# A recommendation tower: each load of 125 partitions as one of 112 and one of 13

## The diff under test

Each of the ten table loads, one transfer into 125 partitions, becomes two transfers on the same queue: partitions 0 to 111 and partitions 112 to 124. Both count on the table's semaphore, and ScalarE waits for 32 in place of 16.

```diff
 SEL_P = SEL_ROWS // SEL_K
+SEL_P16 = SEL_P // 16 * 16
...
+            def load_table(f):
+
+                sp.dma_start(raw(f)[0:SEL_P16], tables_selected[f, 0:SEL_P16]).then_inc(table_in[f], 16)
+                sp.dma_start(raw(f)[SEL_P16:], tables_selected[f, SEL_P16:]).then_inc(table_in[f], 16)
+
             sp.dma_start(row_no[:, :], row_numbers).then_inc(row_no_in, 16)
-            sp.dma_start(raw(0), tables_selected[0]).then_inc(table_in[0], 16)
+            load_table(0)
             load_id_row(0, 0, 0)
             load_id_row(0, 0, 1)
-            sp.dma_start(raw(1), tables_selected[1]).then_inc(table_in[1], 16)
+            load_table(1)
...
                 load_id_row(0, 0, f)
                 if f >= RAW_SLOTS:
                     sp.wait_ge(table_ready, f - RAW_SLOTS + 1)
-                sp.dma_start(raw(f), tables_selected[f]).then_inc(table_in[f], 16)
+                load_table(f)
...
             for f in range(N_SEL):
-                act.wait_ge(table_in[f], 16)
+                act.wait_ge(table_in[f], 32)
```

## What the kernel has to compute

```python
e = jnp.stack([tbl_0[ids[:, 0]], ..., tbl_31[ids[:, 31]]], axis=1)   # 2048 x 32 x 128
dots = jnp.einsum('bfd,bgd->bfg', e, e)
z = dots[:, iu, ju]                                  # 496 pairs, k=1
h = jnp.concatenate([z, dense_ctx], axis=1)          # 512
h = jnp.maximum(h @ W_top1 + b_top1, 0.0)            # 512
h = jnp.maximum(h @ W_top2 + b_top2, 0.0)            # 256
y = h @ W_top3
```

## Where the time went without the edit

| | |
|---|---|
| time, median of 3 runs | 483.03 us (482.62 to 486.81) |
| profiled execution, its span | 482.2 us |
| TensorE matmul busy | 391.0 us (81%) |
| VectorE busy | 240.1 us (50%) |
| ScalarE busy | 150.2 us (31%) |
| GpSimd busy | 335.4 us (70%), 352 gathers of 952 ns |
| GpSimd's idle time before gathers, issue | 103.9 us, 341 times, longest 0.3 us |
| GpSimd's idle time before gathers, waiting for TensorE's turns | 15.1 us, 10 times, longest 12.4 us |
| ScalarE idle until a table had landed | 47.3 us, 10 times |
| DMA rate over the span | 87 GB/s |

### Profiler output for the unedited kernel

One profiled execution on the slowest core, in us unless ns is written; L12 is line 12 of the kernel. 1 busy time (PEld: TensorE's weight loads), 2 busy tenths in 40 slices (PEclk: granted clock), 3 DMA queues, 4 the chain that ended last, 5 costly groups with the idle time before them and its releaser, 6 DMA issues.

```text
span 482.2 us, 16007 instructions
## 1 busy us (share of the span) xinstructions
PE 391.0 (81%) x6624; PEld 362.7 (75%) x6624; DVE 240.1 (50%) x698; ACT 150.2 (31%) x315; POOL 335.4 (70%) x356
## 2 busy tenths in 40 slices
PE   0555669899989898968969898969879798967846
PEld 0554569797979797957969797959879697956836
DVE  1467479556555555635535655535645555411010
ACT  1032223242424243322404332413414232321411
POOL 5777707777777777777777777777777777777700
PEclk9857559899999999989979999989979999988988
DMA  6555843333333323233323333333323332222200
GB/s 139 157 170 175 222 118 89 90 74 91 79 89 76 91 72 90 74 81 79 81 70 83 80 82 86 76 89 77 77 67 87 75 89 63 56 57 53 56 9 0
DMA packets 30470, 41.81 MB, mean 87 GB/s; under 512 B 11986, under 2 KB 23010, under 8 KB 30404
## 3 DMA queue, kind: packets, MB, share of 16 engines
q0 software_dynamic: 11264, 23.09, 19.4%
q1 hardware_dynamic: 16804, 17.52, 13.9%
q10 hardware_dynamic: 2336, 0.19, 0.4%
HBM read 40.76 MB, written 0.01 MB: 85 GB/s over the span
## 4 chain that ended last, share of the span: by engine, by line
PE 59%; issue 12%; DMA 11%; POOL 9%; DVE 6%; ACT 2%; SPq 1%; POOLq 0%; DVEq 0%; ACTq 0%
PE sel_ps L279 26%; DMA rows_T<-tables_selected 11%; PE x_ps L311 10%; PE gram_ps L293 10%; POOL gathered L240 9%; PE rows_ps L264 6%; PE x_ps L320 5%; DVE onehot L500 3%; DVE pairs L508 2%; PE x_ps L327 1%; PE x_ps L302 1%; ACT table_hi L453 1%; DVE pairs L513 1%; DMA gathered<-table,tile_ids 1%; SPq L193 0%
## 5 line engine op out<-in xcount | busy, mean ns | idle before, releaser
L240 POOL DMA_INDIRECT gathered<-table,tile_ids x352 | 335.2, 952 | 122.2 <-issue 103.9
L500 DVE TENSOR_SCALAR onehot<-id_rows,row_no 128x256 fp32r<-128x256 int32 x640 | 198.8, 379 | 94.3 <-PE sel_ps L279 92.7
L279 PE MATMUL sel_ps<-onehot,table_hi 125*128 125x256 f32 x640 | 182.6, 317 | 38.2 <-DVE onehot L500 35.6
L279 PE MATMUL sel_ps<-onehot,table_lo 125*128 125x256 f32 x640 | 173.5, 302 | 2.1 <-issue 2.0
L279 PEld LDWEIGHTS sel_ps<-onehot,table_hi 125*128 125x128 f32 x640 | 134.8, 211 | 47.1 <-issue 43.1
L279 PEld LDWEIGHTS sel_ps<-onehot,table_lo 125*128 125x128 f32 x640 | 135.5, 212 | 0.6 <-issue 0.5
L399 ACT ACTIVATE rows_T<-sel_ps 128x256 f32<-128x256 f32 x80 | 50.4, 630 | 124.3 <-PE sel_ps L279 86.6
L293 PE MATMUL gram_ps<-rows_T 128*32 128x32 f32 x4096 | 57.7, 202 | 35.1 <-issue 31.6
L293 PEld LDWEIGHTS gram_ps<-rows_T 128*32 128x32 f32 x4096 | 47.8, 111 | 45.6 <-issue 41.0
L393 ACT ACTIVATE rows_T<-rows_ps 128x512 f32<-128x512 f32 x96 | 55.9, 589 | 68.8 <-PE rows_ps L264 64.9
L508 DVE STREAM_TRANSPOSE pairs<-gram_ps 128x1024 f32<-128x1024 f32 x16 | 20.0, 1250 | 97.5 <-PE gram_ps L293 97.5
(11 more groups left out here) (12 smaller groups left out, 47.4 us busy)
## 6 DMA issues: line engine op xcount, KB each, us to landing
id_rows<-ids_selected SPq DMA_DIRECT2D x80, 128.0 KB
gathered<-table,tile_ids POOLq DMA_INDIRECT x352
rows_T<-tables_selected SPq DMA_DIRECT2D x10, 500.0 KB
w_sb<-w SPq DMA_DIRECT2D x1, 1024.0 KB, 12.4
w_sb<-w SPq DMA_DIRECT2D x1, 512.0 KB, 14.1
tile_ids<-ids ACTq DMA_DIRECT2D x16, 11.0 KB
out<-y_sb ACTq DMA_DIRECT2D x16, 0.5 KB
mask<-upper_mask SPq DMA_DIRECT2D x1, 128.0 KB, 6.5
```

The source lines that it names most:

```text
L240: nc.gpsimd.indirect_dma_start(gathered[:, a % 2, g, :], None, tables_gathered[g], bass.IndirectOffsetOnAxis(ap=slot_id, axis=0)).then_inc ...
L279: last = nc.tensor.matmul(sel_ps[:, q % 2, 0, :], part[0:SEL_P, f, k, :], onehot[0:SEL_P, h, kk, :], start=(k == 0 and part is table_hi), ...
L500: last = nc.vector.tensor_scalar(onehot[:, h, kk, :], id_rows[:, slot, :], row_no[:, k:k + 1], None, ALU.is_equal)
```

## Expected

Past the start GpSimd's gathers were taken to pace the kernel; closing its gap before the first turn gives 483.0 - 12.1 = 470.9 us. Forecast 471 us, between 468.5 and 477.

## Measured

The edit saved 2.5% of the run time.

The kernel with the change took 472.79 us (median of 4 runs, 472.34 to 473.32), against 482.99 us before (4 runs, 482.62 to 486.81): 10.2 us less by the medians. The ratio on record is 0.9752, that is 12.0 us less, with a 95% interval of 0.9707 to 0.9798, 9.8 to 14.2 us less; the ratio of the two medians alone would be 0.9789. The span of the profiled execution went from 482.2 to 470.5 us.

What follows compares the result with a forecast made beforehand.

Steps and rivals of the forecast that it cites:

- That the 125 rows go to 5 engines: Table loads: a 125-row transfer runs on 5 of 16 DMA engines, 5.9 us a table, against 1.9 us over 16.
- That 5.9 us came so near to the spacing: Table loads: 0.512 MB over 5 engines at 17.2 GB/s each takes 5.9 us, near the 6.15 us seen.
- That VectorE would set the pace behind quick loads: Start-up: VectorE paces at 3.7 to 4.2 us a table; nine spacings fall from 55.3 to 34 to 38 us.
- That only GpSimd's gap can be won: GpSimd's 12.38 us wait for TensorE's first turn, less the usual 0.30 us: 12.1 us; the rest is absorbed.
- The size: Whole kernel: 12.1 us won, 483.0 to 470.9 us, the tail behind the gathers staying.
- The way to the other side: Table queue: twenty transfers crowd it, last table lands 3 us later, gap grows, 486 us; chance of slower 0.03.

## Afterwards

### Why the prediction was right

The cause of the measured gain: by the packet counts a load of 125 rows ran on 5 of the 16 DMA engines (before, at most five packets of table rows were in flight at a time in all but 2.3 of the 57.1 us in which any were), so the ten tables came 6.15 us apart, and GpSimd, whose gathers pace the kernel to its end, stood still for 12.38 us until TensorE had done with the tables. Divided into 112 and 13 rows, the loads use 16 and 13 engines by the same counts (24 packets more for each table, up to 19 in flight), from the fourth table on they outrun VectorE, and GpSimd no longer stands still. The time fell from 482.99 to 472.79 us.

- **That the 125 rows go to 5 engines** was put forward as a sign: 0.512 MB at the 17.2 GB/s of a busy engine is 5.9 us over 5 engines, near the 6.15 us seen, and 1.9 us over 16. The count of five held, and the first table's packets were in flight for 5.8 us whole and for 2.2 us divided. With 115 and 10 rows, where 115 is 5 x 23, the kernel took 483.94 us, against 485.12 us before beside it (the interval of the ratio, 0.9950 to 1.0012, includes 1), although it had just as many transfers as with the change; with 120 and 5 rows, where 120 is 15 x 8, it took 471.93 us. The packets of the queue agree to the last one with one packet of 4 bytes for each engine: 16,804 whole, 17,044 with 112 and 13, 16,904 with 115 and 10, 16,954 with 120 and 5. The theory written down ahead of those two runs, the largest number of engines up to 16 that divides the rows, gives 5 for 125, 5 for 115, 15 for 120 and 16 for 112, and 13, 10 and 5 for the small parts. The counts agree with it in all four kernels (of a divided table they give the sum of its two parts alone: 29, 15 and 20), and so does what was in flight: more than five packets of table rows at a time in 7.7 of 55.9 us with 115 and 10 rows, in 28.0 of 34.5 us with 120 and 5. Other row counts of a table were not run, and the counts do not tell why the rows are spread so. Which five engines they were no view here shows.
- **That 5.9 us came so near to the spacing** was in part luck. The 17.2 GB/s is a mean over all packets of the queue, small ones too. Before, the tables' own packets of 4,096 bytes took 184 ns on the mean, 22.2 GB/s, so a table kept each of five engines busy for 25 x 184 ns = 4.6 us. An estimate from the trace's other packets fills the rest of the 6.15 us: if they are spread evenly over the 16 engines, each engine also spends 0.6 us on the ids of a table (8 packets of 72 ns) and 1.2 us on the 4.9 gathers of that time (16 packets each, so one of 246 ns on each engine). That makes 6.4 us, so by this estimate the five engines were full.
- **That VectorE would set the pace behind quick loads**, at 3.7 to 4.2 us a table, held: 3.76 us from the fourth table on. The nine spacings fell from 55.35 to 38.0 us, the upper end of the 34 to 38 us that were forecast. What is over 9 x 3.76 = 33.8 us lies in the first two spacings, 5.20 and 6.65 us; the third table was issued only at 11.31 us, as told below. The forecast left out that the first table would come earlier too: its low part started 3.3 us earlier (6.68 in place of 10.02 us). So the first turn came 21.8 us earlier, where 17 to 21 us were forecast; this changed nothing, since all beyond 12.1 us is absorbed.
- **That only GpSimd's gap can be won** was the step that sized the forecast. It held. The first turn came 21.8 us earlier, but the span fell only by 11.7 us: the gap of 12.38 us shrank to 0.30 us, and the rest ended where GpSimd was still gathering the first two tiles. Two runs show it from both sides. With VectorE made to do every low part twice, the first turn came 9.4 us later than with the change, and the time stayed at 473.35 us. With only the last three tables divided the first turn came 7.3 us earlier than before, GpSimd still waited 3.91 us, its last gather came 6.6 us earlier, and the time fell by 7.5 us (3.7 to 9.4 us by the interval): as long as the gap is open, the time follows the first turn about one for one.
- **The size**: 12.1 us were forecast. By the medians 10.2 us were measured, by the ratio on record 12.0 us (9.8 to 14.2 us), and in the traces the span fell by 11.7 us. The profiled executions account for the difference between 11.7 and 10.2 us: a run's time is 1.8 us above its span wherever both are on record, so the profiled span before, 482.2 us, stands for about 484.0 us (an estimate), 1.0 us above the median, and the one after is the fastest of its four (472.34 us). That the last gather moved by 11.9 us, so near to 12.1 us, has some luck in it: GpSimd reached the place of the gap 1.0 us earlier than before, because it started 0.2 us earlier and five of its first 44 gathers took over 1 us (up to 1.36 us) in place of six (up to 1.73 us), and lost 1.2 us over the 307 steps behind it (385.4 us in place of 384.2 us).
- **The way to the other side**, that twice the transfers would crowd the engines and land the last table 3 us later, did not come about. The engines were crowded (a table row's packet took 248 ns on the mean in place of 184 ns), but ScalarE began the last table's high part at 42.22 us in place of 64.28 us.

### What to carry to other kernels

Look at the row count of every load that something waits for, and try another cut of the rows: here, as the packet counts are read above, 125 and 115 rows ran on 5 engines, 120 on 15 and 112 on 16, and a cut at 112 or at 120 took 2.5% off the time (ratios 0.9752 and 0.9744), for ten more issues of 0.41 to 0.54 us on SyncE with the cut at 112. The packets of the queue, less the contiguous runs of its transfers, told how many engines they used (by that reading). Before reckoning what a quicker start is worth, find the engine that paces the rest and take its idle time at the seam; here a start 21.8 us quicker made the span 11.7 us shorter, and the rest was absorbed.

### What the runs showed of the hardware that was not expected

With more engines at work each of them carried the tables more slowly, 16.0 in place of 23.5 GB/s by the tables' own packets. The table queue from 5 to 45 us, before and then with the change:

```profile
q1 hardware_dynamic: 4393, 4.80, 41.5%
```

```profile
q1 hardware_dynamic: 6118, 7.59, 80.9%
```

In 40 us x 16 engines that is 18.1 GB/s for each busy engine before and 14.7 GB/s after. The two stretches do not carry the same loads (the weights, 1.5 MB, are issued at 34.86 us with the change and at 45.98 us before), but the packets of 4,096 bytes alone, the table rows, show the same: 174 ns each before (23.5 GB/s) and 256 ns after (16.0 GB/s). So with more in flight (on the mean over the stretch 7.2 table packets in place of 3.6) a packet took longer here. By the records the engines were full (80.9% for this queue and 20.9% for that of the gathers) and all queues together moved 238 GB/s in this stretch (170 GB/s before). The loads were only a little ahead of VectorE: ScalarE's high parts of tables 5 and 9 were done at 29.15 and 43.28 us, 0.55 and 1.41 us before VectorE took them.

```profile
28.09 1.06 ACT L459 ACTIVATE table_hi<-rows_T 125x1024 fp32r<-125x1024 f32 x1 [2.18 <-DMA rows_T<-tables_selected]
...
42.22 1.06 ACT L459 ACTIVATE table_hi<-rows_T 125x1024 fp32r<-125x1024 f32 x1 [1.76 <-DMA rows_T<-tables_selected]
```

What holds the rate down there wasn't tried.

The issue of the third id row was held up on the queue of the loads, right behind the dense load of 2,048 pieces of 64 bytes, though its slot was free and nothing in the program made it wait. SyncE's timeline, before and then with the change:

```profile
4.39 0.49 SPq L204 DMA_DIRECT2D dense_sb<-dense  x1
4.92 10.50 SPq L193 DMA_DIRECT2D id_rows<-ids_selected  x1
```

```profile
5.73 0.44 SPq L210 DMA_DIRECT2D dense_sb<-dense  x1
6.21 5.05 SPq L194 DMA_DIRECT2D id_rows<-ids_selected  x1
```

It took 10.50 us before and 5.05 us after, and the third table is issued behind it in both. In both it ended 0.8 to 0.9 us before the last 64-byte packet of the dense load was through (16.22 and 12.16 us), and it was long wherever the tables ran on few engines: 9.77 us with the tables loaded as 115 and 10 rows, 5.00 us as 120 and 5. That the many pieces of the dense load are the reason was not tested.
